# Last two attention groups in an order of their own, the last one by halves, with part of the low exponentials and the scan weights on GpSimd

## The chip, the cores and the metric

The kernel runs on the 8 cores of one Trainium2 chip, each core on one of the 8 batch elements, with no communication. The metric is the device time in microseconds of the slowest core; lower is better.

## What is computed

The reference, cut to its two layers (`_gn` is a group norm with one channel per group, so mean and variance are taken per channel over the whole image):

```python
# x: (8, 64, 128, 32) float32
def attention(X, Wq, bq, Wk, bk, Wv, bv):      # 3x3 convolutions, dilation 2
    q, k, v = conv(X, Wq, bq), conv(X, Wk, bk), conv(X, Wv, bv)
    attn = jax.nn.softmax(jnp.einsum('bhqf,bhkf->bhqk', q, k), axis=-1)
    return jnp.einsum('bhqk,bhkf->bhqf', attn, v)

def scan_layer(inputs, w, b):                  # over the 128 columns, last first
    def step(h, xcol):
        g = relu(conv_col(xcol + h) + b)       # 5 taps along the 64 rows
        return (g, g)
    ...
x = x + attention(_gn(x), ...)
x = x + scan_layer(_gn(x), ...)
```

## The kernel before

One core has an image of 64 rows, 128 columns and 32 channels. Every float32 product is made of float16 (or bfloat16) parts: each operand is split into a high part and the low rest, and the products high-high, high-low and low-high are added in PSUM.

**Start and first norm.** Statistics of x, the scales and the split of the convolution weights, up to about 17 us.

**Attention.** The 64 rows are taken in 8 groups of 8 rows (`NG` = 8, groups 0 to 7), and every engine has its own loop over the groups, with semaphores between them. For group g:
- ScalarE normalises the input (`normalise`), makes its high part (`hi`), evacuates q and k twice (`evac_qk`, 128x512), evacuates v's high part (`evac_v`) and takes the exponential twice from `ps_t` (L476 `pt` in float32, L477 `ph` in float16, 128x1024 each).
- VectorE makes the low input part (`lo`, L652), copies q and k (`copy_hi`), takes the row maximum (`row_max`, L700), the low exponential pt - ph (`lo_exp`, L706, 128x1024), v's low part (`lo_v`, L674), the division by the row sum (`normed`, L666 and L668), adds the result to x (`residual`, L660) and takes the statistics of the second norm (`stats2`, L680).
- GpSimd makes the low part of q and k (`lo_qk`, L353, 128x512). SyncE copies parts of q and k between partitions by DMA (`move`): two copies of high parts for the scores, four of low parts for the shifted scores.
- TensorE makes the convolutions (`conv_qk`, L825; `conv_v`, products at L791 into `ps_v`), the scores for the row maximum (`scores`, L848, into `ps_s`), the scores again in full precision with the maximum subtracted (`shifted_scores`, L862, L867, L872, into `ps_t`), probabilities times v (`values`, at L791 into `ps_o`) and two transposes (`to_rows`, L898).

There is one buffer each of `ps_s`, `ps_t`, `ps_v` and `ps_o`, so that the shifted scores of a group wait for the exponentials of the group before (`exp_done`), `conv_v` for v's low part (`v_done`), and `values` for the division before it (`norm_done`). The order on TensorE in step g is scores(g), conv_qk(g+2), to_rows(g-2), shifted_scores(g), conv_v(g+1), values(g-1). On VectorE it is normed(g-2), row_max(g), lo_exp(g-1), lo_v(g), lo(g+3), copy_hi(g+2), residual(g-2), stats2(g-2). After the loop both finish groups 6 and 7. In step 3 VectorE also runs `split_scan_weights` (L643 to L647), which clamps and splits the weights and the bias of the second layer.

**Second norm and scan.** bn_aggr, two averages over partitions by TensorE, and the scale; then the scan of the second layer, 127 dependent steps between TensorE (L995) and VectorE (L748, L757), while ScalarE and GpSimd prepare inputs and results in chunks of 16 columns.

Of the kernel before, what the change touches and what calls it, by code (L numbers as in the profile page):

```python
# [26 lines left out]
ALU = mybir.AluOpType  # L27
# [7 lines left out]
P = 128  # L35
# [32 lines left out]
def build(nc, x_rows, x_taps, w_conv, w_scan, bias_row, out):  # L68
    with ExitStack() as ctx:
# [6 lines left out]
        def sem(name):  # L76
            return ctx.enter_context(nc.semaphore(name))
# [141 lines left out]
        exp_done = sem("exp_done"); pl_done = sem("pl_done"); vh_done = sem("vh_done"); pv_mm = sem("pv_mm"); recip = sem("recip"); norm_done = sem("norm_done")  # L219
# [13 lines left out]
        def over_groups(eng, step):  # L233

            for g in range(NG):
                step(g, g % 4, g // 4)
# [10 lines left out]
        def exists(g):  # L247
            return not isinstance(g, int) or g < NG
# [53 lines left out]
        def _(pool):  # L302
# [46 lines left out]
            def lo_qk(g, s):  # L349

                pool.wait_ge(qq_done, g + 1)
                pool.wait_ge(qk_done, g + 1)
                nc.gpsimd.tensor_tensor(qkl[s][:], qk[s % 2][:], qq[s][:], ALU.subtract).then_inc(qkl_done, 1)  # L353

            for g in range(2):
                lo_qk(g, g)

            def step(g, s, quarter):
                if exists(g + 2):
                    lo_qk(g + 2, (s + 2) % 4)  # L360

            over_groups(pool, step)

            pool.wait_ge(scan_w_ok, 1)

# [29 lines left out]
        def _(act):  # L395
# [71 lines left out]
            def step(g, s, quarter):  # L467
                s2 = s % 2
                if exists(g + 2):
                    evac_qk(g + 2, (s + 2) % 4)  # L470
                act.wait_ge(shifted, g + 1)

                if not isinstance(g, int) or g >= 2:
                    act.wait_ge(pv_mm, g - 1)

                nc.scalar.activation(pt[s2][:], ps_t[:], ACT.Exp, scale=s_scale[:])  # L476
                nc.scalar.activation(ph[s2][:], ps_t[:], ACT.Exp, scale=s_scale[:]).then_inc(exp_done, 1)  # L477
# [70 lines left out]
        def _(dve):  # L548
# [92 lines left out]
            def split_scan_weights():  # L641
                dve.wait_ge(wl_in, 16 * 3)
                link(nc.vector.tensor_scalar(wsh[:], wb[:], G_TOP, -G_TOP, ALU.min, ALU.max))  # L643
                nc.vector.tensor_scalar(cst_w[64:65, :], b_row[64:65, :], G_TOP, -G_TOP, ALU.min, ALU.max)
                link(nc.vector.tensor_scalar(cst_w[96:97, :], b_row[96:97, :], G_TOP, -G_TOP, ALU.min, ALU.max))
                nc.vector.tensor_tensor(wsl[:], wb[:], wsh[:], ALU.subtract)
                nc.vector.tensor_tensor(cst_w[96:97, :], b_row[96:97, :], cst_w[96:97, :], ALU.subtract).then_inc(scan_w_ok, 1)  # L647
# [8 lines left out]
            def residual(g, s):  # L656

                dve.wait_ge(t_mm, g + 1)
                cols = xo[:, bass.ds(g * (2 * W), 2 * W)]
                nc.vector.scalar_tensor_tensor(cols, ps_x[:, 0:2 * W], unscale_v[:], cols, ALU.mult, ALU.add).then_inc(resid, 1)  # L660


            def normed(g, s):

                dve.wait_ge(pv_mm, g + 1)
                nc.vector.reciprocal(rs[s][:], ps_ov[:, :, C]).then_inc(recip, 1)  # L666
                dve.wait_ge(recip, g + 1)
                nc.vector.tensor_tensor(on[s][:], ps_ov[:, :, 0:C], rs[s][:].unsqueeze(2).to_broadcast([P, GROWS, C]),  # L668
                                        ALU.mult).then_inc(norm_done, 1)
# [33 lines left out]
            def lo_exp(g, s):  # L703

                dve.wait_ge(exp_done, g + 1)
                nc.vector.tensor_tensor(pl[s][:], pt[s][:], ph[s][:], ALU.subtract).then_inc(pl_done, 1)  # L706

            def step(g, s, quarter):
                s2 = s % 2
                if not isinstance(g, int) or g >= 2:  # L710
                    normed(g - 2, s2)
                row_max(g, s2)
                if not isinstance(g, int) or g >= 1:
                    lo_exp(g - 1, 1 - s2)
                lo_v(g, s2)
                if exists(g + 3):
                    lo(g + 3, (s + 3) % 4)
                if exists(g + 2):
                    copy_hi(g + 2, (s + 2) % 4)
                if not isinstance(g, int) or g >= 2:  # L720
                    residual(g - 2, s2)
                    stats2(g - 2)
                if g == 3:
                    split_scan_weights()

            dve.wait_ge(unscale_ok, 1)
            over_groups(dve, step)
            normed(NG - 2, 0)
            lo_exp(NG - 1, 1)
            residual(NG - 2, 0)  # L730
            stats2(NG - 2)
            normed(NG - 1, 1)
            residual(NG - 1, 1)
            stats2(NG - 1)

# [52 lines left out]
        def _(pe):  # L788
# [65 lines left out]
            def shifted_scores(g, s, quarter):  # L854

                pe.wait_ge(lo_moved[s], quarter * 64 + 64)
                if not isinstance(g, int) or g >= 1:
                    pe.wait_ge(exp_done, g)
                for tp in range(TP):
                    for j in range(2):  # L860
                        both, cols = slice(2 * C * j, 2 * C * (j + 1)), slice(W * tp, W * tp + W)
                        nc.tensor.matmul(ps_t[:, j, tp, :], kk[s][both, cols], qq[s][both, cols],  # L862
                                         start=(tp == 0), stop=False, skip_group_check=True)
                for tp in range(TP):
                    for j in range(2):
                        rows, cols = slice(2 * C * j, 2 * C * j + C), slice(W * tp, W * tp + W)
                        nc.tensor.matmul(ps_t[:, j, tp, :], kl[s][rows, cols], qq[s][rows, cols],  # L867
                                         start=False, stop=False, skip_group_check=True)
                pe.wait_ge(max_done, g + 1)
                for j in range(2):  # L870
                    for tp in range(TP):
                        last = nc.tensor.matmul(ps_t[:, j, tp, :], nmax[s % 2][:, j, tp:tp + 1].to_broadcast([P, P]), identb[:],  # L872
                                                start=False, stop=(tp == TP - 1), skip_group_check=True)
                last.then_inc(shifted, 1)


            def values(g, s):

                pe.wait_ge(pl_done, g + 1)
# [3 lines left out]
                for j in range(2):  # L883
                    for tp in range(TP):
# [35 lines left out]

            def step(g, s, quarter):
                s2 = s % 2
                scores(g, s, quarter)
# [5 lines left out]
                if exists(g + 1):  # L929
                    conv_v(g + 1, (s + 1) % 4)  # L930
# [161 lines left out]
```

## Time and profile before

| | |
|---|---|
| median of 3 runs | 146.51 us (146.0 to 146.93) |
| the profiled execution | 146.94 us |
| its span, slowest core (7) | 145.1 us |
| spans of the 8 cores | 143.1 to 145.1 us |
| TensorE / VectorE / ScalarE / GpSimd busy | 119.6 / 102.5 / 89.3 / 31.1 us |

The span runs from the first to the last instruction of the core; the time of a run has 1.8 us more around it. Times in the rows are microseconds from the start of the span. A row of the timeline has start, length, engine, line, operation, output<-inputs, shapes and count, and in brackets how long the engine was idle before and who released it. A length counts from the start of the instruction to its end, and instructions of one engine overlap a little. The granted clock is a share of TensorE's 2.4 GHz: 1.00 is 2.4 GHz, 0.50 is 1.2 GHz.

### The profile page before, as it was taken

To read this page: it belongs to the slowest core of one execution; us is meant where nothing else is said; L and a number is where in the kernel's file an instruction comes from. 1 tells how busy PE (TensorE), PEld (TensorE's weight loads), DVE (VectorE), ACT (ScalarE), POOL (GpSimd) and SP (SyncE) were. 2 spreads that over 40 slices of the span, in tenths; PEclk is the share of its full clock that TensorE was granted. 3 is DMA by queue.
4 is the path that set the end of the run, shared out by engine and by line. 5 is a ranking of instruction groups with operands and counts; after the bars stand their busy time and mean duration, and the time that the engine had idled before them with its cause. 6 is when DMAs were issued, how large, how long until landed. Compare 5 with 4: busy or idle time off the path is not lost.

```text
span 145.1 us, 4519 instructions; the slowest of 8 cores (143.1 to 145.1 us)
## 1 busy us (share of the span) xinstructions
PE 119.6 (82%) x1839; PEld 84.9 (58%) x1839; DVE 102.5 (71%) x397; ACT 89.3 (62%) x163; POOL 31.1 (21%) x64
## 2 busy tenths in 40 slices
PE   4617996899999889685435999999999999999881
PEld 1113352468668467473224786868687777778660
DVE  7538823656989998869747677777777777777771
ACT  4004947799999657557207997979594949641000
POOL 6900733333033032000001213131313121120200
PEclk9985579999999999999755555555555555555555
DMA  4999101111111101100000000110000101010101
GB/s 141 183 306 313 42 0 34 54 48 47 45 34 43 43 21 46 46 5 0 0 5 0 2 7 0 42 37 5 29 8 5 37 9 37 5 37 0 42 0 37
DMA packets 5640, 6.51 MB, mean 45 GB/s; under 512 B 1138, under 2 KB 4084, under 8 KB 5620
## 3 DMA queue, kind: packets, MB, share of 16 engines
q1 hardware_dynamic: 5620, 6.23, 14.5%
q8 instruction: 14, 0.23, 0.6%
q14 instruction: 6, 0.05, 0.1%
HBM read 3.57 MB, written 1.08 MB: 32 GB/s over the span
## 4 chain that ended last, share of the span: by engine, by line
PE 62%; DVE 24%; DMA 5%; issue 4%; ACT 2%; SPq 1%; ACTq 0%; DVEq 0%
PE ps_qk L825 9%; PE ps_s L995 7%; PE ps_t L995 7%; DMA xo<-x_rows 5%; PE ps_v L791 5%; DVE pl L706 4%; PE ps_o L995 4%; PE ps_v L995 4%; PE ps_qk L995 3%; DVE nmax L700 3%; PE ps_x L995 3%; PE ps_s L807 2%; DVE gl_hi L748 2%; PE ps_t L948 2%; DVE gr_hi L748 2%
## 5 line engine op out<-in xcount | busy, mean ns | idle before, releaser
L353 POOL TENSOR_TENSOR qkl<-qk,qq 128x512 f16<-128x512 f32 x8 | 9.3, 1160 | 29.3 <-ACT qk L430 15.3
L517 ACT ACTIVATE res<-xo,wtb 64x128 f32<-64x128 f32 x16 | 8.2, 510 | 5.7 <-POOL og L385 5.5
L476 ACT ACTIVATE pt<-ps_t,s_scale 128x1024 f32<-128x1024 f32 x8 | 8.9, 1117 | 3.8 <-PE ps_t L872 3.8
L378 POOL TENSOR_TENSOR xll<-xl,xlh 128x136 f16<-128x136 f32 x8 | 3.5, 442 | 35.0 <-ACT xl L489 35.0
L700 DVE TENSOR_REDUCE nmax<-ps_s 128x8 bf16<-128x1024 f32 x8 | 9.7, 1216 | 1.5 <-PE ps_s L848 1.5
L429 ACT ACTIVATE kk<-ps_qk,bqk,scales 128x512 f16<-128x512 f32 x8 | 6.2, 779 | 7.2 <-PE ps_qk L825 6.9
L489 ACT ACTIVATE xlh<-xo,bi,sc 64x128 f16<-64x128 f32 x15 | 9.0, 603 | 1.8 <-DVE bi L740 1.5
L807 PE MATMUL ps_s<-xl 128*128 128x512 f16 x18 | 8.2, 628 | 2.1 <-DVE xl L579 2.1
L443 ACT ACTIVATE gst<-ps_x,eps 128x1 f32<-128x1 f32 x2 | 0.5, 261 | 15.2 <-PE ps_x L799 15.2
L706 DVE TENSOR_TENSOR pl<-pt,ph 128x1024 f16<-128x1024 f32 x8 | 9.7, 1217 | 0.0
L489 ACT ACTIVATE xl<-xo,bi,sc 64x128 f32<-64x128 f32 x16 | 9.6, 600 | 0.2
L791 PE MATMUL ps_v<-wh,xh 128*128 128x64 f16 x96 | 8.1, 193 | 1.7 <-DVE vl L674 1.7
L477 ACT ACTIVATE ph<-ps_t,s_scale 128x1024 f16<-128x1024 f32 x8 | 8.9, 1113 | 0.0
L825 PE MATMUL ps_qk<-xh,wh 128*128 128x512 f16 x24 | 7.2, 412 | 1.8 <-ACT qk L430 1.8
L791 PE MATMUL ps_v<-wlo,xh 128*128 128x64 f16 x96 | 8.0, 193 | 0.0
L791 PE MATMUL ps_v<-wh,xl 128*128 128x64 f16 x96 | 8.0, 193 | 0.0
L385 POOL TENSOR_TENSOR og<-og,res 128x264 f32<-128x264 f32 x7 | 5.2, 741 | 13.2 <-ACT og L528 13.1
L825 PE MATMUL ps_qk<-xh,wlo 128*128 128x512 f16 x24 | 7.1, 409 | 0.0
L652 DVE TENSOR_TENSOR xl<-xn,xh 128x512 f16<-128x512 f32 x8 | 6.0, 744 | 1.4 <-ACT xh L419 1.4
L791 PE MATMUL ps_o<-vh,ph 128*128 128x33 f16 x64 | 5.7, 178 | 1.3 <-DVE pl L706 1.3
L373 POOL TENSOR_TENSOR xrl<-xr,xrh 128x128 f16<-128x128 f32 x7 | 2.9, 420 | 17.6 <-ACT xr L489 17.6
L791 PEld LDWEIGHTS ps_v<-wh,xh 128*128 128x128 f16 x96 | 5.2, 98 | 2.3 <-DVE vl L674 2.0
(265 smaller groups left out, 416.3 us busy)
## 6 DMA issues: line engine op xcount, KB each, us to landing
raw<-x_taps SPq DMA_DIRECT2D x8, 256.0 KB, 7.7
out<-og SPq DMA_DIRECT2D x8, 132.0 KB, 1.8
xo<-x_rows SPq DMA_DIRECT2D x3, 256.0 KB, 3.0
kk<-kk SPq DMA_DIRECT2D x16, 32.0 KB, 1.9
qq<-qkl SPq DMA_DIRECT2D x16, 32.0 KB, 1.9
kl<-qkl SPq DMA_DIRECT2D x16, 32.0 KB, 1.9
wtb<-w_conv SPq DMA_DIRECT2D x1, 289.0 KB, 7.2
xo<-x_rows SPq DMA_DIRECT2D x2, 128.0 KB, 6.2
```

The source lines that it names most:

```text
L353: nc.gpsimd.tensor_tensor(qkl[s][:], qk[s % 2][:], qq[s][:], ALU.subtract).then_inc(qkl_done, 1)
L429: nc.scalar.activation(kk[s][:], ps_qk[:], ACT.Identity, bias=bqk[:], scale=qk_scale).then_inc(kk_done, 1)
L476: nc.scalar.activation(pt[s2][:], ps_t[:], ACT.Exp, scale=s_scale[:])
L477: nc.scalar.activation(ph[s2][:], ps_t[:], ACT.Exp, scale=s_scale[:]).then_inc(exp_done, 1)
L489: return nc.scalar.activation(to, columns(frm, chunk, odd), ACT.Identity, bias=bi2[frm, 0:1], scale=sc2[frm, 0:1])
L517: nc.scalar.activation(late[to, :, t0:t0 + COLS], columns(frm, chunk, 1), ACT.Identity, bias=bv[frm])
L700: nc.vector.tensor_reduce(nmax[s][:], ps_s[:], AX_X, ALU.max, negate=True).then_inc(max_done, 1)
L706: nc.vector.tensor_tensor(pl[s][:], pt[s][:], ph[s][:], ALU.subtract).then_inc(pl_done, 1)
L791: last = nc.tensor.matmul(out_ap, lhsT, rhs, start=(n == 0), stop=(n == len(pairs) - 1))
L807: nc.tensor.matmul(ps_s[:, 0].rearrange("p t w -> p (t w)"), xl[3][:, 0, 0:P], xl[3][:, :, 0:W], start=True, stop=True)
L825: last = nc.tensor.matmul(ps_qk[:], w_[:, d, 0:P], x_[s][:, :, DIL * d:DIL * d + W], start=(w_ is wh and x_ is xh and d == 0), stop=(x_ is ...
L995: mm = nc.tensor.matmul(acc(n), w_[:, d, :], state[:, d:d + width], start=False, stop=last and d == 1, skip_group_check=True)
```

## The change

- `split_scan_weights` goes from VectorE (step 3) to GpSimd (step 1, behind lo_qk(3)), each operation waiting for the one before.
- TensorE leaves its loop after step 5. In step 5 scores(6) is put ahead of conv_v(6); then it runs shifted_scores(6), scores(7), to_rows(4), values(5), conv_v(7), shifted_scores(7), to_rows(5), values(6), to_rows(6), values(7), to_rows(7).
- VectorE leaves its loop after step 5 too and follows the written order below.
- The low exponential of group 5 is done by halves (the index j, 128x512): the first on VectorE, the second on GpSimd. That of group 6 is done whole on GpSimd. That of group 7 is done by halves on VectorE.
- The shifted scores and the exponentials of group 7 are made by halves, with semaphores of their own, and so are the waits of `values`(7).

```diff
@@ gpsimd
+            def split_scan_weights():
+                ...
+                pool.wait_ge(wl_in, 16 * 3)
+                pool.wait_ge(gn1_ok, 1)
+                pool.wait_ge(qkl_done, 4)
+                link(nc.gpsimd.tensor_scalar(cst_w[64:65, :], b_row[64:65, :], G_TOP, -G_TOP, ALU.min, ALU.max))
+                link(nc.gpsimd.tensor_scalar(cst_w[96:97, :], b_row[96:97, :], G_TOP, -G_TOP, ALU.min, ALU.max))
+                link(nc.gpsimd.tensor_scalar(wsh[:], wb[:], G_TOP, -G_TOP, ALU.min, ALU.max))
+                link(nc.gpsimd.tensor_tensor(wsl[:], wb[:], wsh[:], ALU.subtract))
+                nc.gpsimd.tensor_tensor(cst_w[96:97, :], b_row[96:97, :], cst_w[96:97, :], ALU.subtract).then_inc(scan_w_ok, 1)
+                ...
+            def lo_exp(g, s, halves):
+                pool.wait_ge(exp_done, g + 1)
+                pool.wait_ge(pv_mm, g - 1)
+                nc.gpsimd.tensor_tensor(pl[s][:, halves], pt[s][:, halves], ph[s][:, halves], ALU.subtract).then_inc(pl_pool, 1)
+
             def step(g, s, quarter):
                 if exists(g + 2):
                     lo_qk(g + 2, (s + 2) % 4)
+                if g == 1:
+                    split_scan_weights()
 
             over_groups(pool, step)
+            lo_exp(NG - 3, 1, slice(1, 2))
+            lo_exp(NG - 2, 0, slice(0, 2))
@@ scalar
+                if g < NG - 1:
+                    act.wait_ge(shifted, g + 1)
+                    nc.scalar.activation(pt[s2][:], ps_t[:], ACT.Exp, scale=s_scale[:])
+                    nc.scalar.activation(ph[s2][:], ps_t[:], ACT.Exp, scale=s_scale[:]).then_inc(exp_done, 1)
+                else:
+                    for j, (ready, full, done) in enumerate(((shifted_first, 1, exp_first), (shifted, NG, exp_done))):
+                        act.wait_ge(ready, full)
+                        nc.scalar.activation(pt[s2][:, j], ps_t[:, j], ACT.Exp, scale=s_scale[:])
+                        nc.scalar.activation(ph[s2][:, j], ps_t[:, j], ACT.Exp, scale=s_scale[:]).then_inc(done, 1)
@@ vector
+                if g >= NG - 2:
+                    return
                 ...
-                if g == 3:
-                    split_scan_weights()
             over_groups(dve, step)
+            row_max(NG - 2, 0)
+            normed(NG - 4, 0)
+            lo_exp(NG - 3, 1, slice(0, 1))
+            lo_v(NG - 2, 0)
+            row_max(NG - 1, 1)
+            residual(NG - 4, 0)
+            stats2(NG - 4)
+            normed(NG - 3, 1)
+            lo_v(NG - 1, 1)
+            residual(NG - 3, 1)
+            stats2(NG - 3)
+            lo_exp(NG - 1, 1, slice(0, 1), exp_first)
             normed(NG - 2, 0)
-            lo_exp(NG - 1, 1)
+            lo_exp(NG - 1, 1, slice(1, 2))
             residual(NG - 2, 0)
+            normed(NG - 1, 1)
             stats2(NG - 2)
-            normed(NG - 1, 1)
             residual(NG - 1, 1)
             stats2(NG - 1)
@@ tensor
+                if g == NG - 1:
+                    pe.wait_ge(max_done, g + 1)
+                    for j, done in enumerate((shifted_first, shifted)):
+                        ...
+                        last.then_inc(done, 1)
+                    return
                 ...
+            shifted_scores(NG - 2, (NG - 2) % 4, (NG - 2) // 4)
+            scores(NG - 1, (NG - 1) % 4, (NG - 1) // 4)
+            to_rows(NG - 4, 0)
+            values(NG - 3, 1)
+            conv_v(NG - 1, (NG - 1) % 4)
+            shifted_scores(NG - 1, (NG - 1) % 4, (NG - 1) // 4)
+            to_rows(NG - 3, 1)
+            values(NG - 2, 0)
             to_rows(NG - 2, 0)
             values(NG - 1, 1)
             to_rows(NG - 1, 1)
```

## Rows read from the trace of the kernel before

**Rows 1.** The page, chain that ended last: shares of the span by engine.
```profile
PE 62%; DVE 24%; DMA 5%; issue 4%; ACT 2%; SPq 1%; ACTq 0%; DVEq 0%
```

**Rows 2.** Busy time in a stretch, core 7: stretch, length, engines, granted clock, DMA.
```profile
76.90:145.10 68.20, 61.30 (x985) 48.29 (x985) 47.20 (x262) 43.14 (x97) 11.66 (x22) 0.50 0.05 18
```

**Rows 3.** Timeline of TensorE: scores of groups 3, 4 and 5.
```profile
41.05 0.40 PE L848 MATMUL ps_s<-kk,qq 32*128 32x128 f16 x8
...
46.50 0.40 PE L848 MATMUL ps_s<-kk,qq 32*128 32x128 f16 x8
...
52.97 0.40 PE L848 MATMUL ps_s<-kk,qq 32*128 32x128 f16 x8
```

**Rows 4.** Chain of waits, step 3 to 4: start, length, engine, output, line, count.
```profile
46.07 0.55 DVE wsh L643
...
47.90 0.22 DVE rs L666
...
51.22 1.22 PE ps_v L791 x36
```

**Rows 5.** Timeline of VectorE, end of attention.
```profile
67.41 0.43 DVE L680 BATCH_NORM_STATS2 bst<-xo 128x6 f32<-128x256 f32 x1
...
68.38 1.23 DVE L706 TENSOR_TENSOR pl<-pt,ph 128x1024 f16<-128x1024 f32 x1
...
70.71 0.42 DVE L668 TENSOR_TENSOR on<-ps_o,rs 128x256 f32<-128x256 f32 x1
71.92 0.48 DVE L660 SCALAR_TENSOR_TENSOR xo<-ps_x,unscale_v,xo 128x256 f32<-128x256 f32 x1 [0.78 <-PE ps_x L898]
```

**Rows 6.** Timeline of ScalarE: q/k of group 7, exponentials of groups 5 and 7.
```profile
55.45 0.78 ACT L429 ACTIVATE kk<-ps_qk,bqk,scales 128x512 f16<-128x512 f32 x1 [1.93 <-PE ps_qk L825]
56.13 0.77 ACT L430 ACTIVATE qk<-ps_qk,bqk,scales 128x512 f32<-128x512 f32 x1
...
57.90 1.10 ACT L477 ACTIVATE ph<-ps_t,s_scale 128x1024 f16<-128x1024 f32 x1
...
66.23 1.11 ACT L476 ACTIVATE pt<-ps_t,s_scale 128x1024 f32<-128x1024 f32 x1 [2.07 <-PE ps_t L872]
67.24 1.11 ACT L477 ACTIVATE ph<-ps_t,s_scale 128x1024 f16<-128x1024 f32 x1
```

**Rows 7.** TensorE, chain of waits (first two rows) and timeline (the others).
```profile
56.84 1.05 PE ps_v L791 x36
57.90 0.62 PE ps_o L791 x24
...
64.44 0.44 PE L898 MATMUL ps_x<-ident,on 128*128 128x128 f32 x2 [0.43 <-DVE on L668]
64.81 0.40 PE L862 MATMUL ps_t<-qq,kk 64*128 64x128 f16 x8
...
71.19 0.69 PE L898 MATMUL ps_x<-ident,on 128*128 128x128 f32 x2 [0.76 <-DVE on L668]
```

**Rows 8.** GpSimd: its groups by form (busy, mean ns, idle), and one timeline row.
```profile
L353 POOL TENSOR_TENSOR qkl<-qk,qq 128x512 f16<-128x512 f32 x8 | 9.3, 1160 | 29.3 <-ACT qk L430 15.3 <-DVE qq L687 14.0
...
L378 POOL TENSOR_TENSOR xll<-xl,xlh 128x136 f16<-128x136 f32 x8 | 3.5, 442 | 35.0 <-ACT xl L489 35.0
...
L339 POOL TENSOR_SCALAR scales<-wm,factor 128x1 f32<-128x1 f32 x1 | 1.3, 1307 | 0.1
...
39.85 1.16 POOL L353 TENSOR_TENSOR qkl<-qk,qq 128x512 f16<-128x512 f32 x1 [4.11 <-DVE qq L687]
```

**Rows 9.** VectorE's low input part: durations ns min/median/max; then both engines' timelines.
```profile
L652 DVE TENSOR_TENSOR xl<-xn,xh x8: 681/686/1032, 17.1 to 51.1; 128x512 f16<-128x512 f32 x8
...
22.29 1.16 POOL L353 TENSOR_TENSOR qkl<-qk,qq 128x512 f16<-128x512 f32 x1 [2.67 <-ACT qk L430]
...
22.96 1.03 DVE L652 TENSOR_TENSOR xl<-xn,xh 128x512 f16<-128x512 f32 x1 [1.17 <-ACT xh L419]
```

**Rows 10.** Busy time in a stretch, core 0: stretch, length, engines, granted clock, DMA.
```profile
64.00:66.00 2.00, 1.35 (x32) 1.06 (x30) 1.97 (x4) 1.46 (x2) 0.00 (x0) 0.81 0.00 0
```

More of the change, by code:

```diff
@@ L218, in build @@
         v_done = sem("v_done"); s_mm = sem("s_mm"); max_done = sem("max_done"); shifted = sem("shifted")
-        exp_done = sem("exp_done"); pl_done = sem("pl_done"); vh_done = sem("vh_done"); pv_mm = sem("pv_mm"); recip = sem("recip"); norm_done = sem("norm_done")
+        exp_done = sem("exp_done"); exp_first = sem("exp_first"); pl_done = sem("pl_done"); pl_pool = sem("pl_pool"); shifted_first = sem("shifted_first"); vh_done = sem("vh_done"); pv_mm = sem("pv_mm"); recip = sem("recip"); norm_done = sem("norm_done")
         t_mm = sem("t_mm"); resid = sem("resid"); bn2 = sem("bn2")
@@ L356, in _, with link @@
                 lo_qk(g, g)
+            def split_scan_weights():
+                n = [0]
+                def link(ins):
+                    n[0] += 1
+                    ins.then_inc(wl_chain, 1)
+                    pool.wait_ge(wl_chain, n[0])
+                pool.wait_ge(wl_in, 16 * 3)
[6 more added lines that the diff above has]
+                nc.gpsimd.tensor_tensor(cst_w[96:97, :], b_row[96:97, :], cst_w[96:97, :], ALU.subtract).then_inc(scan_w_ok, 1)
+                pool.wait_ge(scan_w_ok, 1)
+            def lo_exp(g, s, halves):
+                pool.wait_ge(exp_done, g + 1)
+                pool.wait_ge(pv_mm, g - 1)
+                nc.gpsimd.tensor_tensor(pl[s][:, halves], pt[s][:, halves], ph[s][:, halves], ALU.subtract).then_inc(pl_pool, 1)
             def step(g, s, quarter):
@@ L470, in step @@
                     evac_qk(g + 2, (s + 2) % 4)
-                act.wait_ge(shifted, g + 1)
                 if not isinstance(g, int) or g >= 2:
                     act.wait_ge(pv_mm, g - 1)
-                nc.scalar.activation(pt[s2][:], ps_t[:], ACT.Exp, scale=s_scale[:])
-                nc.scalar.activation(ph[s2][:], ps_t[:], ACT.Exp, scale=s_scale[:]).then_inc(exp_done, 1)
+                if g < NG - 1:
[7 more added lines that the diff above has]
+                        nc.scalar.activation(ph[s2][:, j], ps_t[:, j], ACT.Exp, scale=s_scale[:]).then_inc(done, 1)
                 if exists(g + 4):
@@ L640, in _ @@
             nc.vector.tensor_tensor(wlo[:], ws[:], wh[:], ALU.subtract).then_inc(split_ok, 1)
[L641 to L647, printed above, removed]
             def lo(g, s):
@@ L700, in row_max, with lo_exp @@
                 nc.vector.tensor_reduce(nmax[s][:], ps_s[:], AX_X, ALU.max, negate=True).then_inc(max_done, 1)
-            def lo_exp(g, s):
-                dve.wait_ge(exp_done, g + 1)
-                nc.vector.tensor_tensor(pl[s][:], pt[s][:], ph[s][:], ALU.subtract).then_inc(pl_done, 1)
+            def lo_exp(g, s, halves=slice(0, 2), ready=exp_done):
+                dve.wait_ge(ready, g + 1 if ready is exp_done else 1)
+                nc.vector.tensor_tensor(pl[s][:, halves], pt[s][:, halves], ph[s][:, halves], ALU.subtract).then_inc(pl_done, 1)
             def step(g, s, quarter):
                 s2 = s % 2
+                if g >= NG - 2:
+                    return
                 if not isinstance(g, int) or g >= 2:
@@ L858, in shifted_scores @@
                     pe.wait_ge(exp_done, g)
+                if g == NG - 1:
+                    pe.wait_ge(max_done, g + 1)
+                    for j, done in enumerate((shifted_first, shifted)):
+                        both, rows = slice(2 * C * j, 2 * C * (j + 1)), slice(2 * C * j, 2 * C * j + C)
+                        for tp in range(TP):
+                            cols = slice(W * tp, W * tp + W)
+                            nc.tensor.matmul(ps_t[:, j, tp, :], kk[s][both, cols], qq[s][both, cols],
+                                             start=(tp == 0), stop=False, skip_group_check=True)
+                        for tp in range(TP):
+                            cols = slice(W * tp, W * tp + W)
+                            nc.tensor.matmul(ps_t[:, j, tp, :], kl[s][rows, cols], qq[s][rows, cols],
+                                             start=False, stop=False, skip_group_check=True)
+                        for tp in range(TP):
+                            last = nc.tensor.matmul(ps_t[:, j, tp, :], nmax[s % 2][:, j, tp:tp + 1].to_broadcast([P, P]), identb[:],
+                                                    start=False, stop=(tp == TP - 1), skip_group_check=True)
+                        last.then_inc(done, 1)
+                    return
                 for tp in range(TP):
@@ L877, in values @@
             def values(g, s):
-                pe.wait_ge(pl_done, g + 1)
+                if g < NG - 2:
+                    pe.wait_ge(pl_done, g + 1)
+                if g == NG - 3 or g == NG - 2:
+                    pe.wait_ge(pl_pool, g - (NG - 4))
                 pe.wait_ge(v_done, g + 1)
@@ L883, in values @@
                 for j in range(2):
+                    if g == NG - 1:
+                        pe.wait_ge(pl_done, NG - 1 + j)
                     for tp in range(TP):
@@ L922, in step @@
                 s2 = s % 2
+                if g >= NG - 2:
+                    return
                 scores(g, s, quarter)
@@ L928, in step @@
                 shifted_scores(g, s, quarter)
-                if exists(g + 1):
-                    conv_v(g + 1, (s + 1) % 4)
+                if g == NG - 3:
+                    scores(g + 1, (s + 1) % 4, (g + 1) // 4)
+                conv_v(g + 1, (s + 1) % 4)
                 if not isinstance(g, int) or g >= 1:
```

## The prediction

> **What bounds the kernel now.** I read the page first. Its chain of waits is TensorE and VectorE handing work to each other, with ScalarE at 2% [rows 1]. Next came busy time by stage: attention ends when the last residual starts at 71.92 us [rows 5], a short normalisation follows, and from 76.90 to 145.10 the scan runs its 127 dependent steps at a granted clock of 0.50, that is 1.2 GHz [rows 2]. The diff leaves the scan and the normalisation alone, so each microsecond by which the residual of group 7 comes earlier should be one off the end. Groups are numbered 0 to 7.
>
> Then I read attention step by step. TensorE's scores of groups 3, 4 and 5 start at 41.05, 46.50 and 52.97, thus 5.45 and 6.47 us apart [rows 3]. The 5.45 step is TensorE's own pace; the long one holds a VectorE chore. The chain shows it: from 46.07 VectorE prepares the scan weights, its division for group 2 waits behind that until 47.90, and TensorE gets v's low part only at 51.22 [rows 4]. In the tail nothing is left to overlap: the last low exponential starts at 68.38, the last product of the division at 70.71, the last residual at 71.92 [rows 5], all in one line.
>
> **The change part by part.**
>
> *Scan weights off VectorE.* Five operations, 46.07 to 47.90, go [rows 4]. The step cannot shrink by all 1.8 us, as TensorE's 5.45 then bounds it: 6.47 - 5.45 = 1.02 us gained [rows 3]. On GpSimd the five stand behind the low q/k part of group 3. GpSimd's 128x512 subtraction takes 1.16 and a 128x136 one 0.44 us [rows 8], so the two 128x256 operations are about 0.7 each and the three on one partition about 0.4 each: 2.6 us, estimated from those rows. No row shows a GpSimd clamp of this width; the one slow scalar operation there took 1.31 [rows 8]. Below: 5 x 0.44 = 2.2; above: 5 x 1.31 = 6.5 us. GpSimd sits idle for 4.11 us in front of its subtraction for group 4 at 39.85 [rows 8], so at worst that one and SyncE's copies behind it slip by 2.4 us. Their first use is behind the scores of group 4 at 46.50 [rows 3], over 5 us after the subtraction: price 0, with that idle time as the cover; without it the step would be held for what the five take.
>
> *Does GpSimd hold VectorE up?* A VectorE subtraction with both inputs in SBUF takes 0.68 us as a rule and once 1.03: it began at 22.96, inside a GpSimd subtraction that ran from 22.29 to 23.45, and ended at 23.99, a usual 0.6 behind it [rows 9]. So the one waited for the other's end. While GpSimd prepares the weights, VectorE's low exponential and low input part of step 2 can each wait for one operation there. Step 2 is TensorE's own pace like step 3, which hides part of it. I take 0.1, range 0 to 0.7, one GpSimd operation.
>
> *Tail, from the exponentials of group 5.* They end at 59.00 before [rows 6], so at 58.0 after the 1.0 gained. Scores of group 6 are now issued in step 5, 0.4 us of TensorE [rows 3] ahead of conv_v of group 6, so row maximum 6 is done when TensorE turns to the shifted scores of group 6 at 58.05 instead of waiting behind the division of group 4.
> - Shifted scores to first exponential: 64.81 to 66.23 = 1.42; two exponentials 66.23 to 68.35 = 2.12 [rows 6, 7]. So group 6 has its exponentials from 59.5 to 61.6.
> - Meanwhile TensorE: shifted scores 1.2 of issue (1.42 less some 0.2 in which the last product runs out), scores of group 7 0.40, transposes 0.44 [rows 3, 7], thus 60.1; values of group 5 want the low exponential. GpSimd does its second half from 58.1 for 1.16, to 59.3 [rows 8]; VectorE's first half stands behind the division (to 58.5) and, by the wait of rows 9, behind GpSimd until 59.3, plus 0.65 = 59.95, in time. Without GpSimd's wait VectorE would be 0.7 earlier and TensorE would not. Values 0.62 to 60.7, conv_v of group 7 1.05 to 61.75 [rows 7], where shifted scores of group 7 start.
> - First half of those is out after 0.6 of issue and 0.2 to run out: 62.55. Four half exponentials: a 128x512 takes 0.77 and follows its neighbour by 0.68 [rows 6], so 3 x 0.68 + 0.78 = 2.8, to 65.35. Whole, they would start at 63.2 and take 2.12, to 65.3: splitting costs nothing and gives the first half at 64.0.
> - GpSimd's whole low exponential of group 6: no row has 128x1024. The slope (1.16 - 0.44) / 376 elements gives 2.14 us; bounds are 1.22, VectorE's own [rows 5], and 2 x 1.16 = 2.32. I take 2.14, being nearest to GpSimd's own rows, so from 61.75 to 63.9; values of group 6 to 64.7.
> - VectorE: division 5, v low 7, residual 5 from 63.45 (0.48) and statistics (0.43) to 64.3, first half low exponential 7 to 64.95, division 6 (0.22 + 0.42) to 65.6, second half to 66.2 [rows 4, 5]. Half values 0.55 (0.3 of issue, the rest waits and run-out) to 66.8, division 7 to 67.45, transposes 0.69 at the low clock [rows 7], residual 7 at 68.2. Before: 71.92. That is 3.7 us earlier, 1.0 of it by the weights and 2.7 by the tail.
>
> The tail's 2.7 us come from three places: 1.22 of the last low exponential becomes 0.65 behind the last exponential, the low exponential of group 6 leaves VectorE, and residual, statistics and v low of earlier groups fill waits.
>
> The Trainium skill (GPSIMD Engine Reference, Engine selection) advises against this: elementwise work with two inputs belongs on VectorE, being about 2x slower on GpSimd. The row agrees in kind, 1.16 for 512 elements there against 0.68 on VectorE [rows 8, 9]. Were the rule all, 1 us would be lost on group 6; here VectorE has other work for that time.
> The Trainium skill (SBUF — State Buffer, Who interferes with whom) has the wait of rows 9 as a lock held for the whole instruction, against VectorE instructions with two SBUF inputs. The sum above has that wait from the row alone.
>
> **The sum.** The profiled execution took 146.94 us, its span 145.1, with 1.8 around it; 3.7 less is 143.2. The median of the runs shown is 146.51, so 146.5 - 3.7 = 142.8. The scan keeps its length.
>
> **Rivals.**
> 1. *GpSimd is late in the tail.* If its 128x1024 takes over 2.5 us (0.35 is the slack between 63.9 plus values, and VectorE's 64.95), or VectorE's half of group 7 waits behind it, group 6's values and with them all else slip one for one. At 3.0 to 3.5 us it costs 0.5 to 1.2: 143.3 to 144.0. For it: no such row, and the wait of rows 9. Against: eight steady 1.16 us [rows 8]. 12%.
> 2. *Only the weights pay.* The copies of q/k low for group 7 are now wanted at 61.75, where 64.81 was the time before [rows 7], and come only 1.0 us earlier: their margin shrinks by 2.1 us. If they land 2.7 late, the tail's gain is gone: 146.5 - 1.0 = 145.5; a part of that gives 144.2 to 145.5. Against: GpSimd's subtractions before them wait only for ScalarE or for the copy of q, never for the tail. 7%.
> 3. *The clock falls before the tail's work (the other side).* On core 0 the granted clock is 0.81 on average from 64 to 66 [rows 10], so it falls in that stretch, before the tail's last work; on core 7 transposes at 64.44 still take 0.44 us and those at 71.19 take 0.69 [rows 7]. The fall is not tied to one event. If it came at about 58, TensorE's 4.3 us of queue between 58 and 62.5 would take up to twice as long and the halves after it 1.3 more: 3.4 to 5.6 us, thus 146.2 to 148.4. It decides if the fall comes before about 60. Against: between 58 and 62 the work is denser than it was before, when the clock held. 4%.
> 4. *A quicker end*: the clock stays at 2.4 GHz through the normalisation; the last transposes take 0.44 for 0.69 [rows 7], two averages gain as much each, some 0.7 us in all: 142.1; were it kept into the scan, its steps would shorten by an amount that no row shows. Against: the waits that let it fall are still there, and the scan sits at 0.50 though TensorE is 90% busy [rows 2]. 7%.
>
> **How the numbers follow.** The forecast case has 70% and a spread of 0.8 us to either side: 142.8, own range 142.0 to 143.6. The range given, 141.9 to 144.2, takes in rival 1 and most of 4. Faster by over 1% means below 145.05; 1% is about what a measurement of this kernel can tell from no change. Faster 0.89, same 0.07 (rival 2 in full, the mild end of 3), slower 0.04.
>
> **What would show it.** Scores of groups 3, 4 and 5 at equal 5.45 us steps; the last residual 3.7 us earlier than 71.92; GpSimd at 1.16 and 2.14 us on the low exponentials; VectorE's first half of group 5 at over 0.68 us because it waits; the scan from the first state to the end as long as before (68.2 us). Wrong it would be if a gap opened before values 6 or before shifted scores 7, or if the clock were low before 60.

## The result, and the profile after

The changed kernel takes 144.60 us, median of 5 runs (143.48 to 145.12), against 146.51 before (146.0 to 146.93). The ratio is 0.987, 95% interval 0.984 to 0.990: 1.9 us faster. The forecast was 142.8 with a range of 141.9 to 144.2, so the direction is right and the size about half of what was said. The ratio is taken from the runs in which neither half of the chip is behind the other; the changed kernel's first profile is of another run, in which cores 4 to 7 took 1.7 us longer, so it is read core by core below.

Run again beside the kernel before on another chip, it gave 144.24 against 146.24, ratio 0.986 (0.981 to 0.990):

> The changed kernel unchanged, as the ground that the other runs of this set are held against. Theory A (a copy of group 7's low parts that lands late on some cores, plus halves of the shifted scores that take TensorE twice as long): about 144.5 us again, ratio 0.987; in the profile some of the eight cores, not all, show TensorE idle for 0.6 to 1.2 us in front of the shifted scores of group 7, put down to the copy into kl, and on these the packet of TensorE's instruction stream starts at most 1.35 us after the last of the four copies was issued. Rival B (the late core is just the one that started late or had the low clock): late cores show no such wait more often than others.

Its profile had two waiting cores (2 and 3) and six that did not wait, which is theory A's picture (on core 2 the packet started 1.40 us after the last issue, just over the 1.35 expected); the table further down has them.

First the steps of attention, in the timeline of TensorE on core 7, the slowest of the changed kernel too. They answer to [rows 3].

```profile
40.28 0.40 PE L884 MATMUL ps_s<-kk,qq 32*128 32x128 f16 x8
...
45.73 0.40 PE L884 MATMUL ps_s<-kk,qq 32*128 32x128 f16 x8
...
51.18 0.39 PE L884 MATMUL ps_s<-kk,qq 32*128 32x128 f16 x8
```

Scores of groups 3, 4 and 5 are now 5.45 and 5.45 us apart. The long step is gone.

GpSimd, which answers to [rows 8], in the timeline of the same core, with one row of VectorE among them:

```profile
35.16 0.29 POOL L369 TENSOR_SCALAR cst_w<-b_row 1x128 f16<-1x128 f32 x1 [0.19 <-POOL qkl L353]
...
35.90 0.40 POOL L371 TENSOR_SCALAR wsh<-wb 128x256 f16<-128x256 f32 x1
36.38 0.67 POOL L372 TENSOR_TENSOR wsl<-wb,wsh 128x256 bf16<-128x256 f32 x1
36.60 1.53 DVE L730 TENSOR_TENSOR pl<-pt,ph 128x1024 f16<-128x1024 f32 x1
37.13 1.29 POOL L373 TENSOR_TENSOR cst_w<-b_row,cst_w 1x128 f16<-1x128 f32 x1
...
57.35 1.15 POOL L380 TENSOR_TENSOR pl<-pt,ph 128x512 f16<-128x512 f32 x1 [0.93 <-ACT ph L505]
60.99 2.12 POOL L380 TENSOR_TENSOR pl<-pt,ph 128x1024 f16<-128x1024 f32 x1 [2.49 <-ACT ph L505]
```

The weights take from 35.16 to 38.42, 3.3 us in all. They hold VectorE once: its low exponential at 36.60 takes 1.53 us, where one alone takes 1.22. TensorE's pace hides most of that: step 2 is 5.45 to 5.54 us long on the eight cores, where it was 5.45. The last GpSimd operation takes 1.29 us for one partition, and ends 0.29 us (the length of a clamp on one partition) behind VectorE's subtraction. The low exponentials take 1.15 and 2.12 us, forecast 1.16 and 2.14.

VectorE's tail, which answers to [rows 5]:

```profile
57.76 1.29 DVE L730 TENSOR_TENSOR pl<-pt,ph 128x512 f16<-128x512 f32 x1
...
64.12 0.48 DVE L684 SCALAR_TENSOR_TENSOR xo<-ps_x,unscale_v,xo 128x256 f32<-128x256 f32 x1 [1.85 <-PE ps_x L956]
64.64 0.43 DVE L704 BATCH_NORM_STATS2 bst<-xo 128x6 f32<-128x256 f32 x1
64.98 0.67 DVE L730 TENSOR_TENSOR pl<-pt,ph 128x512 f16<-128x512 f32 x1
...
66.14 0.68 DVE L730 TENSOR_TENSOR pl<-pt,ph 128x512 f16<-128x512 f32 x1
...
68.89 0.48 DVE L684 SCALAR_TENSOR_TENSOR xo<-ps_x,unscale_v,xo 128x256 f32<-128x256 f32 x1 [0.45 <-PE ps_x L956]
```

The half at 57.76 takes 1.29 us, where one alone takes 0.67: it waits for GpSimd's half, which ends at 58.50. That was in the sum. What was not: VectorE stands idle for 1.85 us in front of residual 5, until TensorE has transposed. TensorE's timeline says why.

```profile
61.83 0.39 PE L901 MATMUL ps_t<-qq,kk 64*128 64x128 f16 x4 [0.78 <-DMA kl<-qkl]
62.15 0.39 PE L905 MATMUL ps_t<-qq,kl 32*128 32x128 f16 x4
62.48 0.40 PE L908 MATMUL ps_t<-identb,nmax 128*128 128x128 bf16 x4
62.80 0.39 PE L901 MATMUL ps_t<-qq,kk 64*128 64x128 f16 x4
63.13 0.39 PE L905 MATMUL ps_t<-qq,kl 32*128 32x128 f16 x4
63.46 0.40 PE L908 MATMUL ps_t<-identb,nmax 128*128 128x128 bf16 x4
63.69 0.39 PE L956 MATMUL ps_x<-ident,on 128*128 128x128 f32 x2
```

Two things stand here. TensorE waits 0.78 us for the copy into kl of group 7. And the 24 products take 1.86 us, from 61.83 to 63.69, where 1.2 was forecast: four products of a half take 0.32 us, as long as all eight took in the old order. The chain of waits names the copy:

```profile
58.23 3.55 DMA kl<-qkl
61.78 0.05 issue
61.83 0.39 PE ps_t L901 x4
```

It was issued at 58.23 and landed 3.55 us later. The usual landing time in the same trace is 1.9 us.

Not every core has this. Here is a measure free of when a core starts: the time from the division of group 1 (its reciprocal) to the last residual, from the timelines of all eight cores. Before, it is 30.75 to 30.86 us on every core.

| run | cores that wait for kl | first division to last residual, cores without / with the wait | slowest span |
|---|---|---|---|
| before | none | 30.75 to 30.86 | 145.1 |
| changed kernel | 2, 4, 7 | 27.64 to 27.94 / 28.51 to 28.63 | 142.8 (core 7) |
| changed kernel, second profile | 2, 3 | 27.63 to 27.69 / 28.29 to 29.16 | 142.1 (core 2) |

A core that does not wait gains 3.2 us at best. One that waits gains 1.7 to 2.6. The time of a run is that of the slowest of eight, and both times that was a core that waited. What lies behind the last residual is unchanged: 4.74 us to the scale of the second norm, then 68.5 to 69.4 us, before and after. The spread within a group is mostly the clock's: on core 0 of the changed kernel the granted clock falls to 0.50 at 62.7, ahead of the transposes of group 6, which take 0.69 us for 0.44, and that core takes 27.94 us.

### The profile page after: what moved, and what is told of

The parts are those of the page before. It is cut to its first block, busy times and chain, and to the rows that moved or that the text cites. A ratio compares the mean times of both kernels' runs of the same rounds, so it can differ in the third digit from the quotient of the medians.

```text
span 142.8 us, 4527 instructions; the slowest of 8 cores (139.7 to 142.8 us)
## 1 busy us (share of the span) xinstructions
PE 120.5 (84%) x1839; PEld 85.0 (60%) x1839; DVE 99.7 (70%) x392; ACT 89.8 (63%) x165; POOL 37.3 (26%) x71
## 4 chain that ended last, share of the span: by engine, by line
PE 73%; DVE 9%; DMA 7%; issue 4%; ACT 3%; SPq 2%; POOL 1%; ACTq 0%; DVEq 0%; POOLq 0%
PE ps_qk L861 12%; PE ps_t L1064 8%; PE ps_s L1064 8%; PE ps_v L1064 4%; PE ps_o L1064 4%; DMA xo<-x_rows 4%; PE ps_qk L1064 4%; PE ps_v L827 4%; PE ps_x L1064 4%; DMA kl<-qkl 2%; PE ps_s L843 2%; PE ps_t L1017 2%; PE ps_o L827 2%; PE ps_s L1017 2%; PE ps_t L925 2%
## 5 line engine op out<-in xcount | busy, mean ns | idle before, releaser
L730 DVE TENSOR_TENSOR pl<-pt,ph 128x1024 f16<-128x1024 f32 (+1 forms) x8 | 9.0, 1129 | 0.0
L504 ACT ACTIVATE pt<-ps_t,s_scale 128x1024 f32<-128x1024 f32 x7 | 7.8, 1120 | 1.3 <-PE ps_t L925 1.2
L505 ACT ACTIVATE ph<-ps_t,s_scale 128x1024 f16<-128x1024 f32 x7 | 7.8, 1114 | 0.0
L861 PE MATMUL ps_qk<-xl,wh 128*128 128x512 f16 x24 | 6.5, 378 | 0.0
L458 ACT ACTIVATE qk<-ps_qk,bqk,scales 128x512 f32<-128x512 f32 x8 | 6.2, 773 | 0.0
```

The source lines that it names most:

```text
L730: nc.vector.tensor_tensor(pl[s][:, halves], pt[s][:, halves], ph[s][:, halves], ALU.subtract).then_inc(pl_done, 1)
L861: last = nc.tensor.matmul(ps_qk[:], w_[:, d, 0:P], x_[s][:, :, DIL * d:DIL * d + W], start=(w_ is wh and x_ is xh and d == 0), stop=(x_ is ...
```

## What holds the copy

The page counts DMA packets by queue. Queue 8 carries 14 packets of instructions, 0.23 MB; TensorE has 3678 instructions, so a packet holds some 260 of them, and no other engine has that many. Cutting the DMA view of core 7 to a few tenths of a microsecond shows where one falls. The first two lines are 59.30 to 59.50, the third is 60.63 to 60.90; in between, from 59.80 to 60.60, no packet starts:

```profile
q8 instruction: 1, 0.02, 38.2%
q1 hardware_dynamic: 9, 0.01, 12.4%
...
q1 hardware_dynamic: 3, 0.00, 6.3%
```

38.2% of 16 DMA engines' time over 0.2 us is 1.2 us for this one packet, which runs from 59.43 to 60.65. The copy issued at 58.23 moves in 32 pieces of 1 KB. Of these, 30 start between 59.40 and 59.73, and the last two only at 60.64 and 60.75, when the packet is over.

Three profiles have this order of copies in full (the changed kernel twice and the alternating one below, 24 cores). On each of the ten cores that wait, the packet starts 1.2 to 1.4 us after the last copy's issue, while the pieces move (1.2 to 1.5 us after it), and two pieces start within 0.02 us of the packet's end. On the other 14 cores it starts 1.5 to 2.1 us after the issue, and all 32 pieces have started by 1.5. So a packet that comes among the copy's pieces holds two of them, and the copy lands after the last piece. The view does not name the DMA engine of a packet; that the two pieces share one with it is read from these times. From the last piece to the landing it is 0.9 us on core 7, and 0.3 on cores that do not wait; why, stays open.

Three runs move one against the other.

### The instruction packet sooner

```diff
             keep_warm(WARM[0])
+            for _ in range(40):
+                nc.tensor.matmul(ps_s[:, 0, 0, 0:1], xl[3][:, 0, 0:P], xl[3][:, 0, 0:1], start=True, stop=True)
```

> 40 one-column products more on TensorE during its idle start, so that every later packet of its instruction stream is fetched 80 instructions sooner, about 1 us near group 7. Nothing else changes. Theory A: the packet no longer falls on the last of the four low copies of group 7; it falls on an earlier one, which has 0.6 us or more to spare; fewer or no cores wait on kl, slowest core 0.5 to 1 us better than the changed kernel. Rival B (late landing has nothing to do with the instruction stream): as many cores wait as before, time the same.

Measured 143.52 against 146.24, ratio 0.981 (0.977 to 0.984). The packet did move, to 0.0 to 1.2 us after the last copy's issue. But seven of eight cores then waited for kl, if shorter, 0.2 to 0.9 us: "fewer or no cores" was wrong. A packet that comes while the last copies are under way holds pieces of more than one; on core 0 the last three land after 2.3, 3.5 and 3.1 us. The time is 0.7 us less than the changed kernel's beside it. The longest wait in the profile is 0.9 us for 1.2, which gives 0.3 of that; the intervals of the two ratios overlap, so the rest may be noise.

### The instruction packet later

The same edit with `range(90)`.

> 90 one-column products more on TensorE during its idle start: 180 instructions, so the packets of 256 instructions that its stream is fetched in fall 76 instructions later than in the changed kernel, 0.8 to 1 us near group 7. Theory A (packet against copy): the packet starts 2 us or more after the last low copy of group 7 was issued, so no core waits for it, all eight take 27.65 us from the division of group 1 to the last residual, and the slowest core is 1.0 to 1.3 us better than the changed kernel, like the run with early kl copies: about 143.1. Rival B (the extra products act by shifting something else): waits on 3 or more cores as with 40 products.

143.34 against 146.45, ratio 0.979 (0.975 to 0.982). The packet starts 1.8 to 2.8 us after the last copy's issue, and no core waits for a copy; the eight take 27.64 to 27.95 us. Rival B falls: 80 instructions more made seven cores wait, 180 made none.

### The copies into kl sooner

```diff
             def move(g, s):
+                if g == NG - 1:
+                    sp.wait_ge(shifted, g - 3)
+                    for j in range(2):
+                        sp.dma_start(kl[s][q[j]], qkl[2][k[j]]).then_inc(lo_moved[s], 16)
+                    ...
```

> The two copies into kl of group 7 are taken from group 6's low part and issued ahead of the others, so this part of the result is not group 7's own; the two copies into qq stay. The last low copy is then issued about 1.2 us earlier (57.0 for 58.2 on the profiled core). Theory A: no core waits for a copy in front of the shifted scores of group 7, the slowest core gains 0.6 to 1.2 us against the changed kernel: 143.5 to 143.9 us. Rival B: the late core stays late and the time stays within 0.3 us of the changed kernel.

143.00 against 146.24, ratio 0.978 (0.975 to 0.981), 1.2 us better than the changed kernel beside it, just over the 0.6 to 1.2 expected. No core waits; 27.64 to 27.87 us. The packet is where it was, 19.1 to 20.1 us behind the division of group 1 (19.0 to 20.0 in the changed kernel's two profiles). The copies are not: the two into kl are issued 2.7 us sooner or more, and the last of the four 0.2 to 1.2 us sooner, so the packet starts 2.0 to 2.6 us after it. As this kernel fills kl of group 7 from group 6's low part, it leaves out part of the result and serves for timing only.

So waiting for that copy costs the slowest core 0.9 to 1.2 us.

## Products by halves

```diff
-                    for j, done in enumerate((shifted_first, shifted)):
-                        both, rows = ...
-                        for tp in range(TP):
-                            (4 products kk, qq; 4 products kl, qq)
+                    for tp in range(TP):
+                        for j in range(2):
+                            nc.tensor.matmul(ps_t[:, j, tp, :], kk[s][both, cols], qq[s][both, cols], ...)
+                    for tp in range(TP):
+                        for j in range(2):
+                            nc.tensor.matmul(ps_t[:, j, tp, :], kl[s][rows, cols], qq[s][rows, cols], ...)
+                    for j, done in enumerate((shifted_first, shifted)):
                         for tp in range(TP):
                             last = nc.tensor.matmul(ps_t[:, j, tp, :], nmax[...], identb[:], ...)
```

> Shifted scores of group 7: the products of high and low parts again alternate between the halves j = 0 and j = 1, as in the kernel before; only the last four products, with the row maximum, are kept by halves. In the changed kernel the 24 products take 1.95 us of issue where 1.2 was forecast. Theory A: back to about 1.2 us, the first half ready at the same 1.14 us, residual 5 about 0.65 us earlier and with it the end, so 0.5 to 0.7 us under the changed kernel. Rival C (the exponentials by halves set the time, not the transposes behind the second half): no gain, within 0.2 us.

143.32 against 146.24, ratio 0.979 (0.975 to 0.983), 0.9 us better than the changed kernel beside it. TensorE's timeline of core 0:

```profile
59.48 0.40 PE L900 MATMUL ps_t<-qq,kk 64*128 64x128 f16 x8
59.81 0.40 PE L905 MATMUL ps_t<-qq,kl 32*128 32x128 f16 x8
60.13 0.62 PE L909 MATMUL ps_t<-identb,nmax 128*128 128x128 bf16 x8
60.59 0.39 PE L957 MATMUL ps_x<-ident,on 128*128 128x128 f32 x2
```

The 24 products take 1.11 us for 1.86. The first half is out after 1.15 us (ScalarE starts at 60.63), the same as by halves, where it was 61.83 to 62.97. Cores that don't wait take 26.96 to 27.03 us, 0.67 less than 27.65. Five cores still waited for kl here, which this edit doesn't touch. Theory A holds, rival C doesn't: it was the transposes behind the second half, and residual 5 behind them, that came late.

The halves j = 0 and 1 lie in different rows of the array (partitions 0 to 63 and 64 to 127). Eight products in alternation take 0.33 us and four of one half 0.32, so neighbours run side by side only when they alternate. The starts of single products show it: with kl, the two of a pair start within 0.004 us of each other in alternation, while products of one half start 0.056 us apart. The Trainium skill (TensorEngine Tiling (Array Packing), Key Properties) says that different tiles load weights and multiply in parallel, and the trace agrees.

There is a second cost. Where the shape of the products changes (64, 32 or 128 rows), the next one starts 0.15 us behind the one before, in place of 0.056. In alternation that happens twice within the 24 products, by halves five times. The Trainium skill (TensorEngine Tiling (Array Packing), Key Properties) says that a change of tiling mode drains the engine, and the 0.09 us more at each change agrees with it. The two causes can be told apart from these starts: 16 products one by one for 8 pairs is 8 x 0.056 = 0.45 us, three changes more are 3 x 0.09 = 0.28, together 0.73 of the 0.75 us between 1.86 and 1.11.

## The parts of the change

### Weights alone

The kernel before, with `split_scan_weights` moved to GpSimd as in the diff and nothing else.

> The kernel before with the scan weights prepared on GpSimd in step 1, all else as before. The prediction: scores of groups 4 and 5 5.45 us apart instead of 6.47, 1.0 us off the end: ratio 0.993. Rival D: GpSimd's operations hold VectorE or the copies, and less than half of it is left (0.998).

145.80 against 146.45, ratio 0.994 (0.991 to 0.997), where 0.993 was expected. Seven cores take 29.70 to 29.85 us, 1.05 less than before, as forecast; one, core 5, took 30.71, with a wait of 2.0 us of VectorE for the products of values, where others wait 1.1. The stretch 59 to 62 on core 5, and on core 4 beside it (engines' busy time, granted clock, DMA), shows what held TensorE there:

```profile
59.00:62.00 3.00, 2.94 (x66) 2.90 (x68) 0.94 (x4) 1.43 (x3) 0.00 (x0) 0.50 0.03 5
...
59.00:62.00 3.00, 2.57 (x78) 2.19 (x74) 1.87 (x5) 1.52 (x3) 0.00 (x0) 1.00 0.02 5
```

On core 5 the granted clock was 0.50 (1.2 GHz) from 58.7 to 62.1 and 1.00 again until 68.9. It fell in a gap of 0.85 us in TensorE's work that core 4 has too, where it stayed at 1.00; what decides between them stays open. TensorE's products for v and values took longer for it.

### Tail alone

The changed kernel with the weights back on VectorE in step 3.

> The changed kernel with the scan weights put back on VectorE in step 3. Theory A: the tail is worth 2.1 us on a core that waits for no copy, 0.6 to 1.5 less on one that does, so 145.1 to 145.5 for the slowest of eight, ratio 0.992 to 0.995. With the weights alone it adds up to the whole change. By the prediction's own sum it would be 2.7 us, ratio 0.982.

145.21 against 146.45, ratio 0.991 (0.988 to 0.994). Six cores take 28.40 to 28.96 us, about 1.9 less than before; two waited for kl and took 29.41 and 29.60. On one of these two the packet came 1.6 us after the last issue, the only core outside the rule above. There too two pieces of the copy start as the packet ends. 1.05 and 1.9 make 2.95 of the 3.2.

### Low exponentials on GpSimd

Both runs stand on the kernel with alternating products and 90 small products:

> Both cures together: products of the halves alternate, and 90 small products at the start move the instruction packet past the copies. Theory A: 26.95 us from the division of group 1 to the last residual on every core, 3.9 us less than before; 142.4 us, ratio 0.973. Rival: the alternating order only pays on cores that wait for the copy, then no better than the later packet alone.

142.86 against 146.45, ratio 0.975 (0.972 to 0.978). All eight take 26.89 to 27.17 us and none waits for a copy by more than 0.05 us. The time on each core is the expected one; the slowest of eight is 0.5 us above the 142.4 expected.

```diff
-            lo_exp(NG - 3, 1, slice(1, 2))         # gpsimd
-            lo_exp(NG - 3, 1, slice(0, 1))         # vector
+            lo_exp(NG - 3, 1)                      # vector
```

> On the kernel with alternating products and the later packet (26.96 us from the division of group 1 to the last residual): group 5's low exponential whole on VectorE, none of it on GpSimd. In the changed kernel VectorE's half takes 1.29 us, of which 0.6 is waiting for GpSimd's half; whole it should take 1.22 and end as early. Theory A: same to 0.1 us on every core, so that GpSimd's half buys nothing. Rival (GpSimd does relieve VectorE here): 0.5 us slower.

142.58 against 146.63, ratio 0.974 (0.970 to 0.977), all cores 26.96 to 27.14. VectorE's timeline, core 1:

```profile
57.03 1.22 DVE L729 TENSOR_TENSOR pl<-pt,ph 128x1024 f16<-128x1024 f32 x1
```

The whole takes 1.22 us, and the half beside GpSimd 1.29. Splitting group 5 buys nothing.

```diff
-            lo_exp(NG - 2, 0, slice(0, 2))         # gpsimd
             lo_v(NG - 1, 1)
+            lo_exp(NG - 2, 0)                      # vector
```

> On the same base: group 6's low exponential whole on VectorE, between v's low part and residual of group 5; GpSimd keeps only half of group 5. VectorE has 0.3 us free there, so 1.14 us of work pushes residual 5 and everything behind it: Theory A: 0.7 to 0.9 us slower on every core (27.7 for 26.96), though GpSimd takes 2.12 us for it. Rival (it is free on VectorE): within 0.2 us.

143.16 against 146.63, ratio 0.978 (0.975 to 0.982), all cores 27.65 to 27.97: 0.7 us slower on the core than with group 6 on GpSimd. VectorE's timeline, core 7:

```profile
59.84 1.22 DVE L729 TENSOR_TENSOR pl<-pt,ph 128x1024 f16<-128x1024 f32 x1
60.97 0.48 DVE L683 SCALAR_TENSOR_TENSOR xo<-ps_x,unscale_v,xo 128x256 f32<-128x256 f32 x1
```

Residual 5 follows without a gap behind it. So here GpSimd's 2.12 us are worth it.

### A version without the small products

The 90 products work only as long as the program's length puts the packet where it is. This one gives the copies time instead: alternating products; q/k low of group 7 on VectorE; the copies in another order.

```diff
+                if g == NG - 3:                                     # vector, step 5
+                    residual(g - 2, s2)
+                    ...
+                    nc.vector.tensor_tensor(qkl[3][:], qk[1][:], qq[3][:], ALU.subtract).then_inc(qkl_done, 1)
+                    stats2(g - 2)
@@ sync, group 7
+                    for j in range(2):
+                        sp.dma_start(qq[s][k[j]], qkl[s][q[j]]).then_inc(lo_moved[s], 16)
+                    for j in range(2):
+                        sp.dma_start(kl[s][q[j]], qkl[s][k[j]]).then_inc(kl_moved, 16)
@@ tensor, shifted scores of group 7, between the products with kk and those with kl
+                    pe.wait_ge(kl_moved, 32)
```

> The changed kernel with alternating products and, in place of the small products at the start, copies that have more time: group 7's low q/k part is made on VectorE (0.7 us instead of 1.16 on GpSimd), both copies into qq are issued ahead of both into kl, and TensorE waits for kl only in front of the products that read it. Theory A: the last copy is issued about 0.5 us sooner and wanted 0.33 us later, so a copy held by the instruction packet costs at most 0.4 instead of 1.2 us, and the slowest core gains 0.5 to 0.9 against the alternating order alone (143.3): 142.4 to 142.8. Rival: the 0.65 us more on VectorE in step 5 pushes the row maximum of group 6 and eats it: 143.3 or more.

142.59 against 146.63, ratio 0.974 (0.971 to 0.977), all cores 26.90 to 27.02, none waiting. Counted from the division of group 1, the last copy is issued 0.05 to 0.45 us sooner (0.5 expected); wanted 0.33 us later, its margin grows by 0.35 to 0.75 us. On all eight cores the packet came 1.7 to 2.3 us after the last issue, behind the copy's pieces, so how well the margin takes a held copy was not put to the test. The row maximum of group 6 is later and hurts nobody. Together with the run that has group 5 on VectorE it is the fastest, and its ratio lies 0.012 under that of the changed kernel run again.

## Why the prediction came out as it did

- **Weights.** Forecast 1.0 us by the steps of 5.45; the traces show 1.05 on a core. GpSimd's five took 3.3 us (2.6 forecast, bounds 2.2 to 6.5), and the price in the step was under 0.1, as taken, though VectorE's low exponential was held by 0.3. About 1.0 of the 3.3 is in the last operation, on one partition, which ran beside that subtraction.
- **VectorE waiting for GpSimd.** Right in place and size: 1.29 us for a half, not on the path that sets the end.
- **GpSimd's 128x1024.** 2.14 forecast, 2.12 measured. Rival 1 did not happen.
- **Shifted scores of group 7.** This term failed: "First half of those is out after 0.6 of issue and 0.2 to run out", within a total of 1.2. They took 1.86 by halves and the first half 1.14. The price of 24 products was carried over from a row where they alternate to an order where they don't. The exponentials by halves made up for the late start, 2.43 us for 2.8 forecast. The transposes and residual 5 could not: 0.67 us of the end, by the alternating run.
- **The copies.** Rival 2 had the place right, the chance and size wrong. It gave 7% and thought of a full loss of 2.7 us. Its argument against looked at the subtractions in front of the copies, and took for granted that a copy issued lands in time. The loss was 0.6 to 1.5 us on two or three of eight cores (waits of 0.65 to 1.2 us, the rest the clock's), enough for the slowest. The rows of the kernel before gave the price. SyncE issued the last copy of group 7 there at

```profile
60.01 0.57 SPq L273 DMA_DIRECT2D kl<-qkl  x1
```

It landed 1.85 us later and was wanted at 64.81 [rows 7], a margin of 2.95 us. Less the 2.1 that the prediction worked out, 0.85 is left. Landing times of up to 3.9 us stand in the trace of the kernel before too (on 32 KB copies of earlier groups, where TensorE waited 0.1 us at most); one of those, 2.1 longer than usual, makes 1.2 us of wait, the longest that was measured.

- **One core for eight.** The sum was made on core 7 and taken off the median. A delay that some cores have and others not has to go in at the slowest: 3.2 us gained on most cores became 1.9 in the time.
- **The clock.** Rival 3 did not happen in the changed kernel: on core 7 the granted clock fell at 66.7, the last transposes took 0.69 us, as taken. Its mild form did on other cores (62.7 on core 0, 0.3 us). With the weights alone one core of eight had the fall at 58.7 that rival 3 feared; it cost 1.0 us there and not 3.4 to 5.6, as the clock came back after 3.4 us. Of rival 4, the last transposes at 0.44 us were there on core 2 of the changed kernel; no core kept the clock into the scan.

The forecast of 3.7 us less 0.67 for the halves is 3.0, near the 3.2 of a core that does not wait; 0.9 to 1.2 less for the copy gives 1.8 to 2.1, and 1.9 was measured. With both causes out, the kernel reaches 142.6 to 142.9, where the prediction had put it, and most cores take 26.9 to 27.0 us from the division of group 1 to the last residual; the prediction's sum gives 68.2 less 41.15, 27.05. On core 0 of the alternating run residual 5 starts 22.18 us behind that division and the last division ends at 26.24, where the sum has 22.30 and 26.30. That the total comes out so close is in part luck: the first half came 0.3 us later than forecast, and the exponentials by halves took 0.4 less.

## What to carry to other kernels

When work is pulled forward, list every transfer that it waits for with its margin, and set the margin against the longest landing time in the trace rather than the median; on eight cores, price it at the slowest one. When a group of small products is split by output half, check which rows of the array neighbours use: alternation was what made them cheap here, and only the last few products needed splitting to release the first half. A slower engine is worth using where the fast one has no gap (group 6), and not where both would read SBUF at once (group 5).

## What the runs showed of the hardware

- TensorE's own instruction stream comes by DMA in packets of 16 KB that last 0.9 to 1.6 us each. One that starts 1.2 to 1.4 us after a 32 KB copy's issue, while its pieces move, goes with two pieces that start only at the packet's end and a landing after 3.4 us or more instead of 1.9. How long the program ahead of it is decides where it falls: with 80 instructions more seven cores waited, with 180 more none.
- Products of 128 columns with 64 or 32 rows start 0.056 us apart when they use the same rows of the array, and in pairs when they alternate between halves: eight take 0.33 us in alternation, four from one half 0.32. A change of shape takes 0.09 us more.
- A GpSimd subtraction on one partition (1x128) took 1.29 us, twice the 0.67 of a 128x256 one just before it. On all 88 cores of the eleven profiles that have it, it started inside a VectorE subtraction with both inputs in SBUF and ended 0.29 us behind that one. This fits the wait of [rows 9] the other way round, GpSimd waiting for VectorE; no run has it alone.
- The granted clock can fall to 0.50 in the midst of attention and come back: on one core of the run with the weights alone, from 58.7 to 62.1 us.
